# Routed experts by scattered rows: 128 tiles of one expert each in place of a dense loop, gathered in layer 2

## The edit

The 16 routed experts leave the loop of layer 1; only the shared net stays in it. For each row VectorE works out four places: each expert owns a region of `slots_scratch` in DRAM, and a running count per expert (matmuls with triangles of ones) gives the next free row in it. POOL scatters each normalised row to its four places with 16 indirect transfers a group. Layer 1 is written out over its 8 groups, with no barrier, and a group's ranking is laid under the next group's attention. After the last group tables of tiles are made, SyncE writes a block of zeros behind each region's rows, and a pipeline takes 128 tiles of 128 rows, two at a time, each with its expert's weights picked by a register, in plain float32, and stores them to `y_scratch`. Layer 2's weights are loaded during the pipeline. In layer 2 POOL gathers four rows of 256 for each row with 16 indirect transfers a group, multiplies them by their weights and adds them (for group 0 VectorE does this). The router's buffers move, and the normalising of the next group moves from slot 5 to slot 13.

```diff
+SHARED = 2
+TOP = 4
+ROUTES = NB * TOP
+REG = T * G + P
+TILES = T * G * TOP // P + E
+PAIRS = TILES // 2
+X_BUFS, Y_BUFS = 4, 3
...
+YN_SLOT = 13
...
+        slots = nc.dram_tensor("slots_scratch", [E * REG + P, D], F32, kind="Internal").ap()
+        y_dram = nc.dram_tensor("y_scratch", [TILES * P, D], F32, kind="Internal").ap()
...
+            sp.wait_ge(zero_block, 16)
+            sp.wait_ge(tab_ready, 2)
+            for e in range(E):
+                row = sp.value_load(pad_row[0:1, e:e + 1], min_val=0, max_val=E * REG)
+                sp.dma_start(slots[bass.ds(row, P), :], a["c_zero"]).then_inc(padded, 16)
+            sp.wait_ge(scattered, 16 * ROUTES * G)
+            sp.wait_ge(padded, 16 * E)
+            late = [(f_wo[:, i], rows(a["L1_ffn_Wo"][i]), wo_loaded) for i in range(NODES)]
+            late += [(f_edge[:, i], rows(a["L1_ffn_We"][DAG[i][0][1]]), edge_q_loaded) for i in range(NODES)]
+            late += [(f_wq[:, i], rows(a["L1_ffn_Wq"][i]), edge_q_loaded) for i in range(NODES)]
+            for p in range(-X_BUFS, PAIRS + Y_BUFS):
+                q = p + X_BUFS
+                if q < PAIRS:
+                    if p >= 0:
+                        sp.wait_ge(xt_ps, p + 1)
+                    for t in range(2):
+                        row = sp.value_load(tab[0:1, 0, 2 * q + t:2 * q + t + 1], min_val=0, max_val=E * REG)
+                        sp.dma_start(xt[:, q % X_BUFS, t], slots[bass.ds(row, P), :]).then_inc(tile_in[q % X_BUFS], 16)
+                if p >= 0 and p % 3 == 0 and late:
+                    dst, src, done = late.pop(0)
+                    sp.dma_start(dst, src).then_inc(done, 16)
+                q = p - Y_BUFS
+                if q >= 0:
+                    sp.wait_ge(y_ready, q + 1)
+                    sp.dma_start(y_dram[2 * q * P:2 * (q + 1) * P, :].rearrange("(t p) d -> p t d", p=P),
+                                 yt[:, q % Y_BUFS]).then_inc(tile_out[q % Y_BUFS], 16)
+            for i in range(Y_BUFS):
+                sp.wait_ge(tile_out[i], 16 * len(range(i, PAIRS, Y_BUFS)))
+            sp.wait_ge(x2_kept, 16 * G)
+            sp.wait_ge(moe_done, 1)
...
-                for k in range(E + 4):
-                    if k < E + 2:
-                        if k >= 2:
-                            pe.wait_ge(h2_done, k - 1)
-                        pe.wait_ge(gu_lo, k + 1)
-                        for w, bk in ((0, 4), (1, 6)):
-                            for c in range(DC):
-                                for i, (hl, xhl) in enumerate(((0, 0), (0, 1), (1, 0))):
-                                    last = mm(bank[bk + k % 2][:, 0:T], w_gu[:, k % 2, w, c, hl, :], xr[:, c, xhl, :],
-                                              start=(c == 0 and i == 0), stop=(c == DC - 1 and i == 2))
-                        last.then_inc(gu_ps, 1)
...
-                    if k >= 2 and k != 3:
-                        down(k - 2)
...
+            for g in range(G + 1):
+                if g < G:
+                    attend(g)
+                    if g + 1 < G:
+                        next_queries(g)
+                    turn_x1(g)
+                    hidden(g, 0)
+                    hidden(g, 1)
+                if g:
+                    count_routes(g - 1)
+                if g < G:
+                    down(g, 0)
+                    down(g, 1)
...
+            def turn_tiles(p):
+                pe.wait_ge(tile_in[p % X_BUFS], 32 * (p // X_BUFS + 1))
+                if p >= 2:
+                    pe.wait_ge(xt_ready, p - 1)
+                for t in range(2):
+                    for c in range(DC):
+                        last = nc.tensor.transpose(bank[p % 2][:, (t * DC + c) * P:(t * DC + c + 1) * P],
+                                                   xt[:, p % X_BUFS, t, c * P:(c + 1) * P], ident[:, :])
+                last.then_inc(xt_ps, 1)
+            def tile_hidden(p):
+                pe.wait_ge(xt_ready, p + 1)
+                if p >= 2:
+                    pe.wait_ge(int2_ready, p - 1)
+                for t in range(2):
+                    e = expert[2 * p + t] = pe.value_load(tab[0:1, 1, 2 * p + t:2 * p + t + 1], min_val=SHARED,
+                                                          max_val=E + SHARED - 1)
+                    for c in range(DC):
+                        last = mm(bank[2 + p % 2][:, t * 2 * M:(t + 1) * 2 * M], xtT[:, p % 3, t, c, :],
+                                  w_in_flat[:, bass.ds(e * (DC * 2 * M) + c * 2 * M, 2 * M)], start=(c == 0), stop=(c == DC - 1))
+                last.then_inc(pair_ps, 1)
+            def turn_hidden(p):
+                pe.wait_ge(int2_ready, p + 1)
+                if p >= 2:
+                    pe.wait_ge(intT_ready, p - 1)
+                for t in range(2):
+                    last = nc.tensor.transpose(bank[4 + p % 2][:, t * P:(t + 1) * P], int2[:, p % 2, t, :], ident[:, :])
+                last.then_inc(int_ps, 1)
+            def tile_out_of(p):
+                pe.wait_ge(intT_ready, p + 1)
+                if p >= 2:
+                    pe.wait_ge(y_ready, p - 1)
+                for t in range(2):
+                    e = expert.pop(2 * p + t)
+                    last = mm(bank[6 + p % 2][:, t * D:(t + 1) * D], intT[:, p % 2, t, :],
+                              w_down_flat[:, bass.ds(e * D, D)], start=True, stop=True)
+                last.then_inc(y_ps, 1)
+            pe.wait_ge(tab_ready, 2)
+            turn_tiles(0)
+            turn_tiles(1)
+            for p in range(PAIRS + 2):
+                if p < PAIRS:
+                    tile_hidden(p)
+                if p + 2 < PAIRS:
+                    turn_tiles(p + 2)
+                if 1 <= p <= PAIRS:
+                    turn_hidden(p - 1)
+                if p >= 2:
+                    tile_out_of(p - 2)
...
+            def place(g):
+                cols = slice(g * ROUTES, (g + 1) * ROUTES)
+                dve.wait_ge(pre_ps, g + 1)
+                link(V.tensor_tensor(slot[:], bank[3][0:S, 0:NB * E].rearrange("p (b e) -> p b e", b=NB),
+                                     carry[0:S].unsqueeze(1).to_broadcast([S, NB, E]), ALU.add))
+                V.tensor_tensor(carry[:], carry[:], bank[3][:, NB * E:(NB + 1) * E], ALU.add)
+                for i, what in enumerate((slot, comb)):
+                    for r in range(TOP):
+                        last = V.scalar_tensor_tensor(by_rank[:, i, r], rank[:], float(r), what[:], ALU.is_equal, ALU.mult)
+                link(last)
+                V.tensor_reduce(slot_f[:, cols].rearrange("p (b r) -> p r b", b=NB), by_rank[:, 0], axis=AX, op=ALU.add)
+                link(V.tensor_reduce(wts[:, cols].rearrange("p (b r) -> p r b", b=NB), by_rank[:, 1], axis=AX, op=ALU.add))
+                V.tensor_copy(row_i[:, cols], slot_f[:, cols]).then_inc(slots_ready, 1)
...
+                if g:
+                    compare_experts()
+                if here:
+                    for h in range(2):
+                        cols = slice(h * TH, (h + 1) * TH)
+                        dve.wait_ge(x_hi, 2 * g + h + 1)
+                        V.tensor_tensor(xr[:, :, 1, cols], xnT[:, :, cols], xr[:, :, 0, cols], ALU.subtract).then_inc(x_lo, 1)
+                if g:
+                    rank_experts()
+                if here:
+                    hidden(g, 0)
+                if g:
+                    pick_experts(g - 1)
+                if here:
+                    hidden(g, 1)
+                if g:
+                    place(g - 1)
...
+            for p in range(PAIRS + 2):
+                if p < PAIRS:
+                    dve.wait_ge(th2_ready, p + 1)
+                    V.scalar_tensor_tensor(hid2[:, p % 2], th2[:, p % 2], 1.0, gated(p)[:, :, 0, :],
+                                           ALU.add, ALU.mult).then_inc(hid2_ready, 1)
+                if p >= 2:
+                    dve.wait_ge(y_ps, p - 1)
+                    if p - 2 >= Y_BUFS:
+                        dve.wait_ge(tile_out[(p - 2) % Y_BUFS], 16 * ((p - 2) // Y_BUFS))
+                    V.tensor_copy(yt[:, (p - 2) % Y_BUFS].rearrange("p t d -> p (t d)"), bank[6 + p % 2][:, :]).then_inc(y_ready, 1)
+                if p < PAIRS:
+                    dve.wait_ge(hid2_ready, p + 1)
+                    if p >= 2:
+                        dve.wait_ge(int_ps, p - 1)
+                    V.scalar_tensor_tensor(int2[:, p % 2], hid2[:, p % 2], 0.5, gated(p)[:, :, 1, :],
+                                           ALU.mult, ALU.mult).then_inc(int2_ready, 1)
...
+            dve.wait_ge(gathered, 16 * ROUTES)
+            for r in range(TOP):
+                for b in range(NB):
+                    last = V.scalar_tensor_tensor(yg[0:S, b, :], routed[0:S, b, r, :], wts[:, b * TOP + r:b * TOP + r + 1],
+                                                  yg[0:S, b, :], ALU.mult, ALU.add)
+                link(last)
...
+            def scatter(g):
+                pool.wait_ge(slots_ready, g + 1)
```

(196 more changed lines are left out.)

497 lines of the change are left out of this document (257 added, 240 removed).

## What the kernel has to compute

```python
scores = sigmoid(x @ gate_kernel) + gate_bias          # [n, 16]; the score of choice is also the weight
group_idx = top_k(sum of the best two of each quad of experts, k=2)
topk_weight, topk_idx = top_k(scores masked to the two quads, k=4)
topk_weight = 2.5 * topk_weight / sum(topk_weight)
combine = scatter of topk_weight to [n, 16]            # 4 of 16 are not zero
g = einsum('nh,ehm->enm', x, w_gate)                   # h=256, m=128
u = einsum('nh,ehm->enm', x, w_up)
y_e = einsum('enm,emh->enh', silu(g) * u, w_down)
y = einsum('ne,enh->nh', combine, y_e)
shared = (silu(x @ sw_gate) * (x @ sw_up)) @ sw_down   # sw_*: 256 x 256
out = y + shared
```

## Where the time went without the edit

| | before |
|---|---|
| time, median of 3 runs | 2727.64 us (2726.11 to 2733.67) |
| profiled execution: its time, span | 2723.05 us, 2721.2 us |
| PE busy (x matmuls) | 2468.1 us, 91% (21008) |
| DVE, ACT, POOL busy | 1556.7, 1208.6, 734.7 us |
| chain that ended last | PE 79%, DVE 11%, ACT 3%, issue 2%, SyncE's queue 2% |
| gate and up products (L647) | 396.1 us in 1728 matmuls |
| down products (L631) | 252.6 us in 1728 matmuls |
| mean granted TensorE clock | 0.966 of full speed |
| DMA | 67.20 MB, mean 25 GB/s |
| a store of 448 KB to `x_scratch` | 3.3 us from issue to landing |

### Its profile

One profiled execution on the slowest core, in us unless ns is written; L12 is line 12 of the kernel. 1 busy time (PEld: TensorE's weight loads), 2 busy tenths in 40 slices (PEclk: granted clock), 3 DMA queues, 4 the chain that ended last, 5 costly groups with the idle time before them and its releaser, 6 DMA issues.

```text
span 2721.2 us, 53918 instructions
## 1 busy us (share of the span) xinstructions
PE 2468.1 (91%) x21008; PEld 2046.4 (75%) x21008; DVE 1556.7 (57%) x3436; ACT 1208.6 (44%) x3558; POOL 734.7 (27%) x763
## 2 busy tenths in 40 slices
PE   4798989898998989699999899899899899899897
PEld 4576767777777768588788688688688788788786
DVE  2356463646555463466665666665665665665664
ACT  0133333333343433355555555555555555555554
POOL 0164636455463636121021021021021021020021
PEclk8799999999999999899999999999999999999999
DMA  7201010201011000300000000000000000000000
GB/s 244 71 28 59 0 59 0 59 13 45 30 29 59 0 7 0 101 15 2 2 22 1 15 8 2 15 8 2 15 8 1 15 8 1 15 8 2 1 8 8
DMA packets 62671, 67.20 MB, mean 25 GB/s; under 512 B 14608, under 2 KB 58384, under 8 KB 62480
## 3 DMA queue, kind: packets, MB, share of 16 engines
q1 hardware_dynamic: 62480, 64.52, 8.1%
HBM read 57.17 MB, written 7.34 MB: 24 GB/s over the span
## 4 chain that ended last, share of the span: by engine, by line
PE 79%; DVE 11%; ACT 3%; issue 2%; SPq 2%; DMA 1%; POOL 1%; POOLq 0%; DVEq 0%; another core or an unknown queue 0%; ACTq 0%
PE bank L682 25%; PE bank L647 11%; PE bank L631 8%; PE bank L689 7%; PE bank L782 6%; PE bank L774 4%; PE bank L795 4%; PE bank L814 4%; PE bank L662 3%; PE bank L580 2%; PE bank L598 2%; ACT arena L1001 1%; SPq L364 1%; DVE stats L1093 1%; PE bank L515 1%
## 5 line engine op out<-in xcount | busy, mean ns | idle before, releaser
L1001 ACT ACTIVATE arena<-bank,smax 112x112 f32<-112x112 f32 x2048 | 543.5, 380 | 107.3 <-DVE smax L1387 107.3
L647 PE MATMUL bank<-xr,w_gu 128*128 128x448 f32 x1728 | 396.1, 381 | 10.6 <-DVE arena L1291 6.8
L1387 DVE TENSOR_REDUCE smax<-bank 112x4 f32<-112x448 f32 x512 | 295.3, 617 | 139.3 <-PE bank L774 128.6
L1394 DVE COPY arena<-bank 112x448 f32<-112x448 f32 x512 | 300.2, 618 | 128.0 <-PE bank L782 127.3
L647 PEld LDWEIGHTS bank<-xr,w_gu 128*128 128x128 f32 x1728 | 332.4, 198 | 42.9 <-DVE arena L1291 9.1
L1597 POOL TENSOR_TENSOR arena<-arena,be_v 112x512 f32<-112x512 f32 x96 | 123.3, 1284 | 788.8 <-ACT arena L960 787.7
L1538 POOL TENSOR_TENSOR w_gu<-arena,w_gu 128x256 fp32r<-128x256 f32 x288 | 211.2, 755 | 258.9 <-ACT w_gu L891 258.9
L631 PE MATMUL bank<-w_dn,inr 128*112 128x256 f32 x1728 | 252.6, 299 | 25.6 <-POOL inr L1545 25.6
L1286 DVE SCALAR_TENSOR_TENSOR arena<-arena,bank 128x448 f32<-128x448 f32 x144 | 89.2, 619 | 326.2 <-ACT arena L935 325.9
L631 PEld LDWEIGHTS bank<-w_dn,inr 128*112 128x112 f32 x1728 | 222.6, 186 | 66.0 <-issue 33.9
L782 PE MATMUL bank<-ident,arena 112*112 112x112 f32 x2048 | 250.3, 260 | 21.7 <-ACT arena L1001 21.6
(11 more groups left out here) (158 smaller groups left out, 3947.1 us busy)
## 6 DMA issues: line engine op xcount, KB each, us to landing
arena<-in_ctx SPq DMA_DIRECT2D x32, 375.0 KB
arena<-in_ctxT SPq DMA_DIRECT2D x8, 1500.0 KB
arena<-in_x SPq DMA_DIRECT2D x8, 448.0 KB, 4.6
x_scratch<-arena SPq DMA_DIRECT2D x8, 448.0 KB, 3.3
arena<-x_scratch SPq DMA_DIRECT2D x8, 448.0 KB
arena<-in_ctxT SPq DMA_DIRECT2D x16, 224.0 KB
out<-arena SPq DMA_DIRECT2D x8, 448.0 KB, 3.4
arena<-in_L_ffn_WeT SPq DMA_DIRECT2D x13, 256.0 KB, 6.5
```

The costliest lines, as they stand in the source:

```text
L647: last = mm(bank[bk + k % 2][:, 0:T], w_gu[:, k % 2, w, c, hl, :], xr[:, c, xhl, :], start=(c == 0 and i == 0), stop=(c == DC - 1 and i == 2))
L1001: last = nc.scalar.activation(pr[0:S, n % SLOTS, i * S:(i + 1) * S], bank[n % STRIPS][0:S, i * S:(i + 1) * S], ACT.Exp, bias=smax[:, n % R ...
L1387: V.tensor_reduce(smax[:, n % RING, :], by_combo(bank[n % STRIPS][0:S, 0:T]), axis=AX, op=ALU.max, negate=True).then_inc(max_ready, 1)
L1394: V.tensor_copy(pT[0:S, r % 2 if r < 4 else 0, j, :], ring_bank("probs", n)[0:S, 0:T]).then_inc(t_copied, 1)
```

## Forecast, written ahead of the run

TensorE was taken to bound the expert loop before, SyncE the new tile pipeline. The terms -983 + 440 + 20 + 30 + 200 + 25 + 15 gave -253 us, so 2475 us, range 2390 to 2580.

## Timing with the edit

The edit saved 12.7% of the run time.

| | before | after |
|---|---|---|
| time, median | 2726.88 us (2722.91 to 2733.67, 4 runs) | 2381.06 us (2378.45 to 2381.62, 4 runs) |
| ratio | | 0.8728, 95% interval 0.8709 to 0.8746 |
| span of the profiled execution | 2721.2 us | 2378.5 us |
| PE busy | 2468.1 us | 2100.2 us |
| POOL busy | 734.7 us | 638.7 us |

The change takes 12.7% off, 345.8 us.

The account below looks back on a forecast made before the run.

Parts of the forecast that it names:

- 592 were forecast: Layer 1's expert loop: routed experts take 592 us of the eight groups' 983 us, and the change takes those out.
- A group of layer 1 at 55 us: Layer 1 after the change: 55 us a group, 440 us for all eight, against 122.9 us a group before.
- the 49 us that a group keeps without routed experts: Layer 1: what is left of a group's 122.9 us once the 592 us of routed experts are out.
- Laying the ranking under the next group: Layer 1: ranking one group under the next lengthens the chain of hand-offs by less than the ranking's busy time.
- TensorE idles more and slows: Layer 1: TensorE idles more; after such idleness the first shared expert already took 4.86 us for 12 matmuls, later 2.44.
- Tile pipeline at 200 us: Added pipeline of 64 tile pairs: SyncE's transfers, register loads and the scatter's landing take 3.1 us a pair, 200 us.
- its lower bound: Tile pipeline, the least sure term: 140 us if TensorE bounds it, up to 290 us if register loads or transfers do.
- Last ranking 20: End of layer 1: 20 us for ranking the last group.
- tables and zeros 30 us: Ahead of the tile pipeline: 30 us for tables and padding.
- Passage to layer 2 at 25 us more: Passage, 29 us before: weight transfers go earlier, 16 POOL gathers and the adding come in their place, 25 us more.
- layer 2 at 15 us more: Layer 2: POOL has idle time, but its gathers may delay the norms by 15 us in all.
- The slow case, 3025 us: POOL held about 5 us per indirect transfer, 80 us a group, some 550 us over forecast; slower had chance 0.03.

## Looking back

### Why the prediction came out too high

The main cause of the gain was seen and sized rightly. Before, all 16 routed experts ran on all 448 rows of a group, 4.63 us each, and TensorE's matmuls bounded that loop. Leaving them out of the kernel before took it from 2727 to 2131 us, 596 us where 592 were forecast. Doing them sparsely, with all else that the change does, costs 250 us of that again (2381 - 2131).

- **A group of layer 1 at 55 us: wrong, and this is the miss.** It takes 44.5 us; layer 1 came out 87 us shorter than forecast, and the whole span 90 us shorter than the sum. The forecast took the 49 us that a group keeps without routed experts and added 6 us, because the ranking is laid under the next group and TensorE idles more. But the 49 us already held both. In the kernel before the ranking lay open for 12.7 us between the shared net's hidden and down products, and the first hidden product already took 4.86 us where later ones took 2.44. The change takes the ranking off that place before it lays it elsewhere.
- **What was found in place of the 6 us.** The kernel before, with only its routed experts left out, takes 47.8 us a group. Against it the changed kernel takes 5.7 us less from the first hidden product to the end of the last down product (14.3 for 20.0 us), 4.1 us more from the scores to the first hidden product (30.2 for 26.1 us), where much of the ranking lies now, and 1.7 us less at the border between groups. So the 10.5 us between 55 and 44.5 are the 6 us added, 1.2 us by which a group kept less than 49, and these 3.3 us. Part of the 1.2 is that VectorE's ranking, left without POOL's splitting of the experts beside it, lay open for 9.7 us and not 12.7; four of its compares took 1.35 us and not 2.44.
- **Laying the ranking under the next group: worth more than its time.** With each group ranked in its own turn again a group takes 51.3 us and the kernel 2410.8 us. Of the 6.8 us, 4.7 are in the counting and the scores, whose matmuls are the same but slower: the counting ran at a granted clock of 0.50 there and at 1.00 with the ranking laid under the next group.
- **No barrier: left out of the sum.** It was described, but no saving was put on it. In the kernel before TensorE stood for 1.7 us between a group's last down product and the next scores. With the changed kernel's scores held until the group's sum it takes 2401.5 us, 20.4 us more: 1.4 us of waiting a group, and then 1.8 us for matmuls at a granted clock of 0.61 instead of 1.00. The kernel before had the wait but not these slower matmuls.
- **TensorE idles more and slows: it hardly slowed further.** The mean granted clock is 0.88 in a group, and 0.89 in the kernel before with its routed experts left out. The two shared hidden products take 6.98 us, where two at full pace would take 4.88; that loss of 2.1 us is no greater than the 2.4 us that the first of them already lost before.
- **Tile pipeline at 200 us: near (212.6), for the wrong reason, so by luck.** The forecast had TensorE at 2.1 us a pair (64 of them are 134 us, for which its lower bound says 140) and SyncE bounding at 3.1. TensorE needs 3.25 us, because a row of 16 float32 matmuls counts two records for each matmul, so that one of 256 columns costs 0.43 us and not 0.24. SyncE needs 2.85 us: its sends took 0.34 to 0.47 us and not 0.67, a register load 0.27 us and the register operation behind it 0.15. With four of twelve records left out the kernel gains 21.5 us of the 55 that TensorE gave up; then SyncE's sending of transfers and loading of registers bounds.
- **Last ranking 20, tables and zeros 30 us: near,** at 19.1 and 35.0. SyncE writes 16 blocks of zeros one after the other in 21 us of the latter.
- **Passage to layer 2 at 25 us more, layer 2 at 15 us more: both too dear,** at 17.3 and 3.0. POOL needs 1.24 us for an indirect transfer of 112 rows; before layer 2 all 16 lie open, and in layer 2 the others cost next to nothing, laid into POOL's idle time.
- **The slow case, 3025 us, did not come.** It needed an indirect transfer to hold POOL for about 5 us, a figure that no row gave. It held POOL 0.93 us, and the 16 of a group take 20 us of its 44.5.

The errors in the sum: -87 in layer 1, -12 in layer 2, -8 in the passage; +13 in the pipeline, +5 ahead of it, -1 in the last ranking and +0.5 at the start.

### What to carry to other kernels

Before a stage is priced as "what remains", list what is still on its chain: work that the change moves must be taken off at its old place before it is added at the new one. Count matmuls in the code against records in the profile before a duration is multiplied. Where TensorE waits, a microsecond of waiting can cost more than a microsecond, since the matmuls behind it can run at a lower granted clock (1.4 us of waiting cost 3.2 us here, and behind 1.7 us at the same place in the kernel before the same product ran at full pace); and a variant that thins TensorE's work can lose its clock and prove nothing.

### What the runs showed of the hardware

An instruction of VectorE on 112x4 elements took 2.93 us where its fellows take 0.17. It began 0.53 us ahead of an addition by POOL over 112x1024 (228.07 to 230.42 us) and ended with it, at 230.5 us. It was seen with each group ranked in its own turn, and the like in the groups before and behind it; in the changed kernel the smaller form is an instruction on as many elements of 1.28 us, which begins 1.08 us behind the same addition and ends with it, at 217.5 us. The Trainium skill, SBUF — State Buffer, "Who interferes with whom", states that the two engines share ports under a lock which the loser waits out in full, and that the first to issue has it. The trace agrees with the full wait; by its starts the instruction of 2.93 us was the first and yet waited, though spans of POOL are rough.

Loading one register from on-chip memory took SyncE 0.27 us (median of 128, 0.262 to 0.435). The Trainium skill, DMA: Bandwidth & Descriptors, "Latency and other measured facts", gives about 600 ns as the floor of such a load; the measurement decides, and here it is less than half.

With the tiles' products thinned to 32 of 256 columns the granted clock stayed at 0.50 for 180 us, with TensorE's records nearly end to end (busy 178 us). With four of eight gate and up records left in, at full width, it was 1.00 over the same stretch.
